# Attention weights times values: split fp16 products, or fp32 products with the values stationary

### What does this kernel compute?

```python
logits = jnp.einsum('bhqd,bhkd->bhqk', Q, Kh) + b
logits = logits + MASK_VALUE * (1.0 - valid)[:, None, None, :]
weights = jax.nn.softmax(logits, axis=-1)
out = jnp.einsum('bhqk,bhkd->bhqd', weights, Vh)
...
x = x + jnp.tanh(g_xattn[0]) * _L0_xattn_ref(ctx_2048, _layernorm(x, axis=-1), L0_xattn_b, itok_Bx1_68_817)
```

### Which lines change?

The values are kept in fp32, with a column of ones, in slots of 48 columns per head, the rest of a slot being zeros (a window of 32 columns over a pair of heads puts one head's values into rows 0 to 15 of a column group and the other's into rows 16 to 31, and both are summed into the same output). They are the stationary operand; the fp32 weights are the moving one, 128 columns. The four heads of a unit write to the four groups of 32 output rows. The result, which has the heads' channels on the partitions, is copied to SBUF by ScalarE and transposed back by two fp32 transposes. There is one exponential for each unit, no low part of weights or values, and the weighted values stand elsewhere in TensorE's order. `token_norm` is on VectorE as before; only its place in the text moves.

```diff
-        vst = ring("vst", [S, H, 2, DH + 1], F16)
+        vst = ring("vst", [S, H, ROWS + ROWS // 2])
...
-            def weights_lo(b, par, i):
-
-                pool.wait_ge(prob_ready, NB * b + i + 1)
-                nc.gpsimd.tensor_tensor(probl[par][:, i, :, :], prob[par][:, i, :, :], probh[par][:, i, :, :],
-                                        ALU.subtract).then_inc(lo_ready, 1)
...
-                for p in (probh, prob):
-                    last = nc.scalar.activation(p[par][:, i, :, :].rearrange("p j s -> p (j s)"), p_exp[i % 2][:, :], ACT.Exp)
-                last.then_inc(prob_ready, 1)
+                nc.scalar.activation(prob[par][:, i, :, :].rearrange("p j s -> p (j s)"), p_exp[i % 2][:, :],
+                                     ACT.Exp).then_inc(prob_ready, 1)
+
+            def evacuate_pv(b):
+
+                act.wait_ge(pv_done, b + 1)
+                if not early(b, 1):
+                    act.wait_ge(attT_done, b)
+                nc.scalar.activation(pvs[:, :, :], p_pv, ACT.Copy).then_inc(pvs_ready, 1)
...
+                    if i == 2 and exists(-1):
+                        evacuate_pv(b - 1)
...
-            def values_lo(b, par):
-                dve.wait_ge(vhi_ready, b + 1)
-                nc.vector.tensor_tensor(vst[par][:, :, 1, 0:DH], heads(call[:, bass.ds(b * 2 * D + D, D)]),
-                                        vst[par][:, :, 0, 0:DH], ALU.subtract).then_inc(v_ready, 1)
...
-                dve.wait_ge(pv_done, b + 1)
-                nc.vector.reciprocal(rden[par][:, :], p_pv[:, :, DH]).then_inc(rden_ready, 1)
+                dve.wait_ge(attT_done, b + 1)
+                nc.vector.reciprocal(rden[par][:, :], p_att[:, :, DH]).then_inc(rden_ready, 1)
...
-                    pe.wait_ge(lo_ready, NB * b + i + 1)
+                    pe.wait_ge(prob_ready, NB * b + i + 1)
                     for j in range(NB):
-                        h = NB * j + i
-                        dst, vh, vl = p_pv[:, h, :], vst[par][:, h, 0, :], vst[par][:, h, 1, :]
-                        nc.tensor.matmul(dst, probh[par][:, i, j, :], vh, start=True, stop=False)
-                        nc.tensor.matmul(dst, probh[par][:, i, j, :], vl, start=False, stop=False)
-                        last = nc.tensor.matmul(dst, probl[par][:, i, j, :], vh, start=False, stop=True)
+                        g, a, k = (NB * j + i) // 2, i // 2, i % 2
+                        window = vst[par][:, 2 * g:2 * g + 2, :].rearrange("p k x -> p (k x)")[:, k * ROWS:(k + 1) * ROWS]
+                        last = nc.tensor.matmul(p_pv[ROWS * j:ROWS * (j + 1), a, :], window, prob[par][:, i, j, :],
+                                                start=k == 0, stop=k == 1)
...
+            def attention_T(b):
+
+                pe.wait_ge(pvs_ready, b + 1)
+                for a in range(2):
+                    last = nc.tensor.transpose(p_attT[:, a, :, :], pvs[:, a, :], idf[:, :])
+                last.then_inc(attT_done, 1)
...
-                    weighted_values(b - 1, 1 - par, (0,))
+                    weighted_values(b - 1, 1 - par, (0, 1))
...
-                    weighted_values(b - 1, 1 - par, (1,))
+                    weighted_values(b - 1, 1 - par, (2, 3))
...
+                if exists(-1):
+                    attention_T(b - 1)
                 if exists(1):
                     shifted_T(b + 1, 1 - par)
-                if exists(-1):
-                    weighted_values(b - 1, 1 - par, (2, 3))
```

More of the change, by code:

```diff
@@ L121, in flamingo_block @@
         prob = ring("prob", [S, NB, NB, S])
-        probh = ring("probh", [S, NB, NB, S], F16)
-        probl = ring("probl", [S, NB, NB, S], F16)
+        pvs = sb("pvs", [S, 2, S])
         rden = ring("rden", [S, H])
@@ L157, in flamingo_block @@
         p_mx = bank[5][:, S * NB // 2:S * NB // 2 + H]
-        p_pv = bank[6][:, 0:H * (DH + 1)].rearrange("p (h c) -> p h c", c=DH + 1)
+        p_pv = bank[6][:, 0:2 * S].rearrange("p (a s) -> p a s", s=S)
+        p_attT = bank[6][:, 2 * S:4 * S].rearrange("p (c a x) -> p a c x", c=NB, a=2)
+        p_att = bank[6][:, 2 * S:4 * S].rearrange("p (h x) -> p h x", h=H)
         p_xnT = bank[7][:, 0:S]
@@ L174, in flamingo_block @@
             "id_zero id_ready iota_ready sel_step gT_zero dve_const kx_ready tanh_ready tg_ready")
-        st1_ready, mv1_ready, var1_ready, rs1_ready, qf_ready, qhi_ready, q_ready, khi_ready, k_ready, vhi_ready, v_ready = sems(
-            "st1_ready mv1_ready var1_ready rs1_ready qf_ready qhi_ready q_ready khi_ready k_ready vhi_ready v_ready")
+        st1_ready, mv1_ready, var1_ready, rs1_ready, qf_ready, qhi_ready, q_ready, khi_ready, k_ready, v_ready = sems(
+            "st1_ready mv1_ready var1_ready rs1_ready qf_ready qhi_ready q_ready khi_ready k_ready v_ready")
         kqT_done, kqT_ready, mhi_ready, q2_ready, q2T_done, q2T_ready = sems(
@@ L180, in flamingo_block @@
         max_done, max_read, exp_done, prob_ready = sems("max_done max_read exp_done prob_ready")
-        lo_ready, pv_done, rden_ready, att_ready, x1_ready, st2_ready, mv2_ready, var2_ready, rs2_ready = sems(
-            "lo_ready pv_done rden_ready att_ready x1_ready st2_ready mv2_ready var2_ready rs2_ready")
+        pvs_ready, attT_done, pv_done, rden_ready, att_ready, x1_ready, st2_ready, mv2_ready, var2_ready, rs2_ready = sems(
+            "pvs_ready attT_done pv_done rden_ready att_ready x1_ready st2_ready mv2_ready var2_ready rs2_ready")
         xn_ready, rescale_ready, res_ready, xnT_done, xnT_ready, xh_ready, xl_ready, route_done, lg_ready = sems(
@@ L339, in step @@
                     norms(b - 2, par)
[L340 to L350, removed]
+                if exists(2):
+                    query_lo(b + 2, par)
+                if exists(-2):
+                    rescaling(b - 2, par)
+                if exists(-3):
+                    tokens_lo(b - 3, 1 - par)
+                if exists(3):
+                    query_scale(b + 3, 1 - par)
                 if at_step(b, B + 1):
@@ L394, in query_hi, with values @@
                                      twice(qf[par][:, :]), ACT.Copy).then_inc(qhi_ready, 1)
-            def values_hi(b, par):
+            def values(b, par):
                 if not early(b, 2):
                     act.wait_ge(pv_done, b - 1)
-                nc.scalar.activation(vst[par][:, :, 0, 0:DH], heads(call[:, bass.ds(b * 2 * D + D, D)]),
-                                     ACT.Copy).then_inc(vhi_ready, 1)
+                nc.scalar.activation(vst[par][:, :, 0:DH], heads(call[:, bass.ds(b * 2 * D + D, D)]),
+                                     ACT.Copy).then_inc(v_ready, 1)
             def evacuate_front(b, par):
@@ L465, in step @@
                     if i == 0 and exists(0):
-                        values_hi(b, par)
+                        values(b, par)
                     if i == 1 and exists(-3):
                         tokens(b - 3, 1 - par)
+                    if i == 2 and exists(-1):
+                        evacuate_pv(b - 1)
                     if i == 3 and exists(-2):
@@ L559, in normalise, with token_norm @@
                                         ALU.subtract, ALU.mult).then_inc(qf_ready, 1)
+            def token_norm(b, par):
+                dve.wait_ge(rs2_ready, b + 1)
+                if not early(b, 2):
+                    dve.wait_ge(xnT_done, b - 1)
+                nc.vector.tensor_scalar(xn[par][:, :], x1s[par][:, :], mv2[par][:, 0:1], rs2[par][:, 1:2],
+                                        ALU.subtract, ALU.mult).then_inc(xn_ready, 1)
             def keys_lo(b, par):
@@ L584, in denominators @@
             def denominators(b, par):
-                dve.wait_ge(pv_done, b + 1)
-                nc.vector.reciprocal(rden[par][:, :], p_pv[:, :, DH]).then_inc(rden_ready, 1)
+                dve.wait_ge(attT_done, b + 1)
+                nc.vector.reciprocal(rden[par][:, :], p_att[:, :, DH]).then_inc(rden_ready, 1)
             def attention(b, par):
                 dve.wait_ge(rden_ready, b + 1)
-                nc.vector.tensor_tensor(p_pv[:, :, 0:DH], p_pv[:, :, 0:DH],
+                nc.vector.tensor_tensor(p_att[:, :, 0:DH], p_att[:, :, 0:DH],
                                         rden[par][:, :].unsqueeze(2).to_broadcast([S, H, DH]), ALU.mult).then_inc(att_ready, 1)
@@ L598, in add_attention @@
                     dve.wait_ge(res_ready, b - 1)
-                nc.vector.scalar_tensor_tensor(heads(x1s[par][:, :]), p_pv[:, :, 0:DH], tg[:, 0:1],
+                nc.vector.scalar_tensor_tensor(heads(x1s[par][:, :]), p_att[:, :, 0:DH], tg[:, 0:1],
                                                heads(xall[:, at(b)]), ALU.mult, ALU.add).then_inc(x1_ready, 1)
@@ L620, in evacuate_q2 @@
                 nc.vector.tensor_copy(q2T[par][:, :, :].rearrange("p j s -> p (j s)"), p_q2T[:, 0:N]).then_inc(q2T_ready, 1)
[L622 to L627, removed]
             def route(b):
@@ L706, in _ @@
             for par in range(2):
```

(6 more changed lines are left out.)

### What did one profiled run look like?

The page is one execution under the profiler, slowest core; times in us unless marked ns, Lnnn a source line. Parts: engine busy times, 40 slices in busy tenths (PEclk is TensorE's granted clock), DMA queues, the critical chain, the costliest instruction groups (busy, mean ns, idle before and its releaser), DMA issues.

```text
span 299.6 us, 6443 instructions
## 1 busy us (share of the span) xinstructions
PE 241.5 (81%) x2202; PEld 139.4 (47%) x2202; DVE 261.1 (87%) x664; ACT 209.6 (70%) x426; POOL 207.9 (69%) x252
## 2 busy tenths in 40 slices
PE   0558777777777777772989999999999999999992
PEld 0336655555555555552424434444444444444430
DVE  5679888888888898988699999899998999989981
ACT  3478989999999998773879876646556556546551
POOL 2988999999999999985458785555554464544551
PEclk9999999999999999999999999999999999999997
DMA  3559600000000000000000000001000100001001
GB/s 82 163 140 266 204 3 3 1 2 2 2 0 4 2 2 0 2 4 0 0 2 2 0 0 2 0 0 36 3 0 0 35 2 0 0 3 35 0 3 35
DMA packets 10448, 7.81 MB, mean 26 GB/s; under 512 B 1664, under 2 KB 9904, under 8 KB 10416
## 3 DMA queue, kind: packets, MB, share of 16 engines
q1 hardware_dynamic: 9840, 7.39, 8.7%
q10 hardware_dynamic: 576, 0.01, 0.1%
HBM read 6.35 MB, written 1.05 MB: 25 GB/s over the span
## 4 chain that ended last, share of the span: by engine, by line
PE 43%; DVE 40%; issue 10%; POOL 4%; DMA 1%; ACT 1%; POOLq 0%; DVEq 0%
PE bank L959 11%; DVE bank L572 11%; PE bank L961 11%; PE bank L960 11%; PE bank L982 3%; DVE bank L799 3%; DVE xn L626 3%; DVE gated L803 3%; PE bank L853 3%; DVE x1s L599 2%; DVE bank L591 2%; POOL sel L333 1%; DVE rden L587 1%; DVE kst L565 1%; DVE st L537 1%
## 5 line engine op out<-in xcount | busy, mean ns | idle before, releaser
L365 POOL TENSOR_TENSOR hidl<-hid,hidh 128x512 f16<-128x512 f32 x64 | 74.2, 1159 | 65.6 <-ACT hidh L493 65.6
L309 POOL TENSOR_TENSOR probl<-prob,probh 128x512 f16<-128x512 f32 x64 | 75.5, 1181 | 1.5 <-ACT prob L411 1.4
L507 ACT ACTIVATE silu<-bank,b1a 128x512 f32<-128x512 f32 x64 | 43.7, 683 | 40.2 <-PE bank L961 39.9
L799 DVE TENSOR_SCALAR bank<-bank,b1b 128x512 f32<-128x512 f32 x64 | 48.3, 754 | 5.9 <-PE bank L961 3.7
L959 PE MATMUL bank<-xh,w1h 128*128 128x512 f16 x128 | 49.4, 386 | 2.1 <-DVE hid L808 1.8
L960 PE MATMUL bank<-xh,w1l 128*128 128x512 f16 x128 | 49.2, 384 | 0.0
L961 PE MATMUL bank<-xl,w1h 128*128 128x512 f16 x128 | 49.0, 383 | 0.0
L493 ACT ACTIVATE hidh<-hid 128x512 f16<-128x512 f32 x64 | 40.2, 629 | 12.1 <-DVE hid L808 11.3
L808 DVE SCALAR_TENSOR_TENSOR hid<-bank,gated 128x512 f32<-128x512 f32 x64 | 44.3, 692 | 2.2
L411 ACT ACTIVATE probh<-bank 128x512 f16<-128x512 f32 x64 | 38.8, 607 | 10.5 <-PE bank L864 10.4
L572 DVE TENSOR_REDUCE bank<-bank 128x4 f32<-128x512 f32 x64 | 43.4, 687 | 1.7 <-PE bank L843 1.7
(11 more groups left out here) (124 smaller groups left out, 518.5 us busy)
## 6 DMA issues: line engine op xcount, KB each, us to landing
call<-in_ctx_dram SPq DMA_DIRECT2D x16, 128.0 KB, 2.3
w1f<-in_L_ffn_w_dram SPq DMA_DIRECT2D x1, 2048.0 KB, 10.5
xall<-in_x_dram SPq DMA_DIRECT2D x16, 64.0 KB, 2.1
out_dram<-outb SPq DMA_DIRECT2D x4, 256.0 KB, 2.3
b2r<-in_L_ffn_b_dram SPq DMA_DIRECT2D x2, 8.0 KB, 3.0
len_i<-in_itok_Bx_dram ACTq DMA_DIRECT2D x1, 8.0 KB, 3.1
kb<-in_L_xattn_b_dram ACTq DMA_DIRECT2D x1, 0.5 KB, 3.2
gx<-in_g_xattn_dram ACTq DMA_DIRECT2D x1, 0.5 KB, 4.0
```

What stands on the lines that cost most here:

```text
L309: nc.gpsimd.tensor_tensor(probl[par][:, i, :, :], prob[par][:, i, :, :], probh[par][:, i, :, :], ALU.subtract).then_inc(lo_ready, 1)
L365: nc.gpsimd.tensor_tensor(hidl[e % HID_SLOTS][:, :], hid[e % 2][:, :], hidh[e % HID_SLOTS][:, :], ALU.subtract).then_inc(hidl_ready, 1)
L799: nc.vector.tensor_scalar(p_hb[par][:, :], p_hb[par][:, :], b1b[:, e:e + 1], W_SCALE * (1.0 - LIMIT), ALU.add, ALU.max).then_inc(lin_ready, 1)
```

### How long did it take before?

| | |
|---|---|
| time, median of 3 runs | 301.22 us (301.15 to 301.24) |
| the profiled execution: time / span | 301.41 us / 299.6 us |
| busy share of the span | TensorE 81%, VectorE 87%, ScalarE 70%, GpSimd 69% |
| attention stage, 80 to 110 us: busy of 30 us | TensorE 21.77, VectorE 26.76, ScalarE 27.03, GpSimd 27.96 |
| expert stage, 200 to 300 us: busy of 100 us | TensorE 93.69, VectorE 86.33, ScalarE 53.38, GpSimd 49.45 |
| chain that ended last | TensorE 43%, VectorE 40%, issue 10%, GpSimd 4% |
| granted TensorE clock | 0.993 of full speed |

### What did the forecast say?

VectorE's round was taken to bound the steady batch of 7.66 us; about 0.85 us a batch over 16 batches gave 13.6 us, less some 3 us for first and last batches and TensorE waits: 290.5 us, range 284 to 299.

### Did it help?

New time over old: 0.973, so faster.

The changed kernel takes 292.88 us (median of 4 runs, 291.93 to 294.55) against 301.19 us before (301.15 to 301.24): 8.3 us less, a ratio of 0.973 with a 95% interval of 0.9684 to 0.9776. The profiled execution took 291.93 us, the fastest of the four, with a span of 290.1 us.

What follows compares the result with a forecast made beforehand.

Steps and rivals of the forecast that it cites:

- the fp32 matmuls: On TensorE, sixteen of 128 columns a batch replace 48 narrow fp16 ones, expected to cost 1 to 2 us.
- VectorE's two normalisations: Query and token normalisation on VectorE, 774 and 581 ns, both to about 350 ns without GpSimd's hold: 0.42 + 0.23 us.
- The exponentials: On ScalarE, four of eight a batch go; said to be off the chain of waits.
- The gain for each batch: Steady batch of 7.66 us, claimed to get about 0.85 us shorter, as the sum of the pieces.
- the wait before the reciprocal: 2.0 us over 10 batches, should go as new transposes precede the shifted queries on TensorE: 0.2 us.
- The low part of the values: 0.29 us that filled a wait for TensorE, so its removal was said to give little.
- 16 batches, 13.6 us: Total gain claimed before deductions, from about 0.85 us a batch over all 16 batches.
- 3 us in all: Deduction from the summed gain, some 3 us for the first and last batches and for waits on TensorE.
- The overlap: On TensorE, neighbouring fp32 matmuls in different column groups overlap, costing 1 to 2 us instead of 7.1 us.
- the way to the other side that the forecast named: Non-overlapping fp32 matmuls delay third and fourth maxima some 1.2 us a batch; kernel 307 us; chance of slower 0.13.

### Why was the prediction right, and where it was off?

The forecast was 290.5 us, with 284 to 299 as the range; measured were 292.88 us against 301.19. The direction, the cause and the gain for each steady batch came out; how many batches gain, and what the fp32 matmuls cost, did not. That the total comes as close as 2.4 us owes something to luck, as errors in the sum offset each other.

- **The main cause.** The forecast said that the gain would not come from fewer instructions on the chain but from VectorE's two normalisations, held up by GpSimd's subtractions. That is so. They fell from 774 to 330 ns and from 581 to 338 ns. With spare subtractions put back on GpSimd in the changed kernel, for which nothing waits, they went back to 905 and 584 ns and the kernel to 302.41 us, which is no faster than the kernel before. With the subtraction alone taken from the kernel before it took 292.23 us, as fast as the whole change.
- **The exponentials.** They were taken to be off the chain. With one exponential instead of two in the kernel before, a steady batch stayed at 7.66 us (the kernel took 304.18 us; its first maximum comes 2.9 us late, behind the edit's own fills). ScalarE's 27.03 busy us of 30 were no limit.
- **The gain for each batch.** 0.85 us was forecast, as 0.42 + 0.23 for the normalisations and 0.2 for the wait before the reciprocal. Steady batches went from 7.66 to 6.81 us or a little less. That sum fits partly by luck: its pieces were a little larger than put down, and what the fp32 matmuls take back was not in it. With weights and values in fp16 in the changed kernel a batch takes 6.67 us, 0.99 less than before. Of this the subtraction alone accounts for 0.70 us (7.66 to 6.96 with it taken from the kernel before), and the shorter way from the shifted queries to the reciprocal for 0.29 us (6.96 to 6.67). The fp32 matmuls then take back 0.14 us in a steady batch. The low part of the values was taken to be worth little, and the way on which it stood lasts 1.19 us with it and without it.
- **The number of batches.** "16 batches, 13.6 us" was too many. The kernels reach the last maximum of the third batch together, at 26.3 us: in the changed kernel GpSimd's initial fills and selections (on the chain from 8.7 to 16.5 us) still hold the start, and the first weighted values then stand on the chain with 1.01 us for eight. The gain is made in the thirteen batches after it, 9.55 us by the last maximum of the sixteenth batch (124.27 and 114.72 us), or 0.73 us for each.
- **The term that was mis-sized: the fp32 matmuls.** The forecast put them at 1 to 2 us of TensorE a batch, and with the fills and drains took off 3 us in all. The overlap came out: in their four column groups sixteen of them take two stretches of 0.78 to 1.01 us, so 1.6 to 2.0 us, where the price of one after another was 7.1 us. What was too small is what they cost the kernel. With weights and values in fp16 it took 287.74 us, so the fp32 matmuls cost 5.1 us, more than the 3 us that were put down for them and for the first and last batches together. Their second half stands ahead of the logits for which the fourth maximum waits: from the fourth batch on this maximum starts 0.80 to 0.93 us after the third, and 1.16 or 1.17 us in the three batches where the granted clock stayed low, against 0.80 us in a steady batch with fp16. In the profiled executions, which lie 4.1 us apart, 0.7 us of the cost is there by the third batch, 2.3 us come in the batches after it and 1.2 us behind the last maximum. This is the way to the other side that the forecast named, at a smaller size than it takes to turn the result. In a steady batch only the fourth maximum comes later for it, though, and not the third as well. Without this cost the gain would have been 13.4 us, near the 13.6 us summed up, but only because 0.85 us for 16 batches stood where 0.99 us for fewer was measured.

Between the kernels the 8.3 us divide so: without the subtraction the kernel before took 292.23 us, so the subtraction is worth 9.0 us; from there to the new path with fp16 weights and values (287.74 us) it is 4.5 us more; the fp32 matmuls take back 5.1 us. The 4.5 us are what is left between two kernels. The earlier reciprocal, 0.28 us in a batch, is read from their traces for most of it; no run changed TensorE's order alone.

### What carries over to other kernels?

Look at the spread of a VectorE instruction's duration, not only its mean: the one that lasts 341 ns at its shortest and 784 in the middle was held up here, and the instruction of GpSimd that ended just before it did was the one that held it. To be sure, take that instruction out, or put one back for which nothing waits. Moving elementwise work to GpSimd isn't free, even off the chain and with nothing waiting for it, when VectorE has `tensor_scalar` work from SBUF to SBUF in its round. And price new TensorE work by where it stands in the order: the fp32 matmuls, on an engine with room, cost 5.1 us, part of it because they stood ahead of the logits that the busiest engine waits for.

### What did the runs show of the hardware?

**The granted clock of a trace can say 1.00 while TensorE runs at half speed.** The profile page of the kernel before shows a clock of 9 tenths and more throughout, that of the changed kernel mostly 5 to 7 tenths in the attention stage. Read alone this says that the change slowed TensorE's clock. Matmuls of 512 columns in the timeline of before (start us, length us), and the window that they lie in (its length, the busy us of TensorE, its weight loads, VectorE, ScalarE and GpSimd, then granted clock, DMA share and GB/s):

```profile
147.00 0.63 PE L961 MATMUL bank<-xl,w1h 128*128 128x512 f16 x1
147.43 0.63 PE L982 MATMUL bank<-gT,sel 128*128 128x512 f16 x1
...
149.11 0.38 PE L960 MATMUL bank<-xh,w1l 128*128 128x512 f16 x1
149.33 0.38 PE L961 MATMUL bank<-xl,w1h 128*128 128x512 f16 x1
```

```profile
140.00:160.00 20.00, 16.32 (x70) 7.42 (x71) 17.26 (x53) 15.85 (x42) 10.95 (x16) 1.00 0.00 1
```

At 147 us they start 0.43 us apart, at 149 us 0.22 us apart, which is the ratio of the two levels, 1.2 and 2.4 GHz, though the row of the window says 1.00 for all of it. Before that point the records of before keep to the slow level through the whole attention stage. The fp32 token transpose shows it, a fixed piece of work (shortest, median and longest ns; first the kernel before, then the changed kernel, then the changed kernel with fp16 weights and values):

```profile
L891 PE MATMUL bank<-idf,xn x16: 444/445/473, 37.0 to 142.7; 128*128 128x128 f32 x16
```

```profile
L892 PE MATMUL bank<-idf,xn x16: 300/302/447, 36.0 to 133.5; 128*128 128x128 f32 x16
```

```profile
L892 PE MATMUL bank<-idf,xn x16: 446/448/475, 35.4 to 129.3; 128*128 128x128 f32 x16
```

So the attention stage before ran at the lower level, that of the kernel with fp16 weights and values as well, and the changed kernel is the one that gets the higher level for parts of it: 302 ns in the middle and 447 at its longest. In the other two kernels the row reads 1.00 through the whole attention stage, whatever the matmuls show. The mean clock of a run is no guide either: of the four runs of the changed kernel the slowest (294.55 us) has the highest, 0.955. The Trainium skill, page "TensorE: Matmul & The Clock Gate", section "Seeing it yourself", warns that the clock's events in a trace have been seen to be unreliable; by the spacing of the matmuls, this trace agrees. It follows that the kernel with fp16 weights and values is 5.1 us faster although its clock is the lower one there. What fp32 costs is the length of the matmuls: 1.01 us for eight at the lower level, against 0.33 us in fp16.

**The clock fell within a burst of matmuls.** In the changed kernel, in short windows (length, TensorE's busy us and instructions, granted clock, share and rate of DMA):

```profile
72.00:72.25 0.25, 0.25 (x8) 1.00 0.00 0
72.25:72.50 0.25, 0.25 (x13) 0.88 0.00 0
72.50:72.75 0.25, 0.25 (x12) 0.50 0.00 0
```

It goes from 1.00 to 0.50 within the first fp32 matmuls of the burst that starts at 72.33 us, and comes back at about 75.85 us. TensorE is busy at the moment of the fall, but it was less so just before: for 0.47 us between 70 and 71 us and for 0.52 us between 71 and 72. In the stretch at the lower level, from 72.44 to 75.85 us, it is busy all the time. The clock falls in nearly every batch. In the 30 us windows of the attention stage this averages out:

```profile
50.00:80.00 30.00, 24.08 (x366) 16.73 (x366) 27.16 (x95) 23.96 (x55) 12.70 (x29) 0.76 0.01 2
80.00:110.00 30.00, 26.57 (x352) 18.51 (x348) 25.77 (x88) 24.14 (x52) 11.21 (x25) 0.61 0.01 2
```

Twice, from 86.1 to 96.3 us and from 99.75 to 110 us, it stays at 0.50 for longer than a batch, and there a batch takes 7.03 and 7.04 us from one last maximum to the next, instead of 6.69 to 6.82. That the four runs of the changed kernel spread over 2.6 us, where those with fp16 weights and values lie within 0.4 us, fits this. Why the clock falls there was not tested.

**The hold isn't a slowdown.** From the fourth to the fifteenth batch a held normalisation ends 0.07 to 0.09 us after the GpSimd subtraction, in the kernel before and in the changed one with spare subtractions, whether it lasts 0.25 or 0.56 us longer than alone. GpSimd's own subtraction lasts 1.15 to 1.24 us beside it.
